# Attention batches written out with new places for logits and P·V, and expert weights split in place during the scatter

**Trace summary.** One profiled execution on the slowest core, in us unless ns is written; L12 is line 12 of the kernel. 1 busy time (PEld: TensorE's weight loads), 2 busy tenths in 40 slices (PEclk: granted clock), 3 DMA queues, 4 the chain that ended last, 5 costly groups with the idle time before them and its releaser, 6 DMA issues. The chain is left out here.

```text
span 1644.6 us, 34542 instructions
## 1 busy us (share of the span) xinstructions
PE 1420.3 (86%) x9809; PEld 917.8 (56%) x9810; DVE 994.5 (60%) x2264; ACT 765.6 (47%) x1577; POOL 694.3 (42%) x826
## 2 busy tenths in 40 slices
PE   3789998998998988998989967998853999999987
PEld 2445455545555545554555535554433888887776
DVE  5697766666776766766767646866555443444433
ACT  2365555554554554555545536110004555555544
POOL 3233433332441342343334222277774555555555
PEclk9699999999999999999999999999986999999999
DMA  8111111111111111111111111145561666665555
GB/s 261 62 58 60 55 56 57 56 59 60 49 56 56 60 57 45 60 59 58 59 57 57 45 39 59 52 141 193 182 217 43 101 95 99 96 102 96 94 92 77
DMA packets 134884, 134.88 MB, mean 82 GB/s; under 512 B 24128, under 2 KB 128320, under 8 KB 134720
## 3 DMA queue, kind: packets, MB, share of 16 engines
q1 hardware_dynamic: 108608, 96.96, 18.7%
q0 software_dynamic: 26112, 35.81, 12.8%
HBM read 34.49 MB, written 47.33 MB: 50 GB/s over the span
## 5 line engine op out<-in xcount | busy, mean ns | idle before, releaser
L654 DVE TENSOR_REDUCE mx<-score 128x1 f32<-128x384 f32 (+3 forms) x704 | 430.8, 638 | 223.2 <-PE score L536 210.2
L427 ACT ACTIVATE PR<-logit 128x512 f32<-128x512 f32 x640 | 368.1, 599 | 415.7 <-PE logit L558 413.3
L360 POOL TENSOR_SCALAR_AFFINE_SELECT PR<-PR 128x640 f32<-128x640 f32 (+2 forms) x384 | 178.6, 495 | 345.1 <-ACT PR L427 345.1
L535 PE MATMUL score<-KS,QS 96*128 96x128 bf16 (+3 forms) x1024 | 276.4, 314 | 46.5 <-issue 17.3
L1560 POOL DMA_INDIRECT out<-e_y,e_rows x136 | 210.6, 1549 | 173.2 <-issue 91.8
L558 PE MATMUL logit<-QS,KS 98*128 98x256 bf16 (+3 forms) x1024 | 243.1, 301 | 37.7 <-DMA QS<-nm 21.6
L535 PEld LDWEIGHTS score<-KS,QS 96*128 96x128 bf16 x1024 | 102.7, 100 | 213.2 <-DVE mx L654 103.5
L1449 PE MATMUL e_pu<-e_w,e_xT 128*128 x816 | 212.5, 396 | 0.0
L536 PE MATMUL score<-tri,identb 128*128 128x128 bf16 x1024 | 204.5, 227 | 0.0
L345 POOL TENSOR_TENSOR rem<-qf,part 128x512 f32<-128x512 f32 x64 | 74.3, 1160 | 294.4 <-ACT part L411 294.4
L571 PE MATMUL opsum<-PR,V_sb 128*32 128x512 f32 (+3 forms) x2048 | 190.7, 445 | 7.0 <-POOL PR L360 5.2
(11 more groups left out here) (156 smaller groups left out, 1957.0 us busy)
## 6 DMA issues: line engine op xcount, KB each, us to landing
QS<-part SPq DMA_DIRECT2D x384, 64.0 KB, 2.6
KS<-part SPq DMA_DIRECT2D x384, 64.0 KB, 2.6
e_rows<-sorted_rows SPq DMA_DIRECT2D x136, 129.0 KB, 2.6
out<-sums SPq DMA_DIRECT2D x16, 512.0 KB, 3.2
x_sb<-x SPq DMA_DIRECT2D x3, 2048.0 KB, 18.5
x_sb<-ew SPq DMA_DIRECT2D x12, 512.0 KB, 6.8
out<-e_y,e_rows POOLq DMA_INDIRECT x136, 3.9
x_sb<-x SPq DMA_DIRECT2D x4, 512.0 KB, 5.2
```

What stands on the lines that cost most here:

```text
L360: pool.affine_select(out=v, in_=v, compare_op=ALU.is_ge, fill=0.0, base=0, pattern=([[0, v.shape[1]]] if k < 2 else []) + [[1, P]], channe ...
L427: act.activation(PR[:, g % 2, (u - LAG) // 5, (u - LAG) % 5, :], logit[:, n % 2, :], ACT.Exp).then_inc(logit_free, 1)
L535: pe.matmul(out, QS[0:ROWS1, h, qt * P:(qt + 1) * P], KS[0:ROWS1, h, 0:cols], start=True, stop=False)
L654: dve.tensor_reduce(mx[:, g % 2, heads[0]:heads[0] + len(heads), qt], score[:, n % 3, 0:cols * len(heads)].rearrange("p (j k) -> p j k", k ...
```

**Timings so far.**

| what | value |
|---|---|
| time, median of 3 runs | 1653.43 us |
| time of the profiled execution | 1646.51 us |
| its span | 1644.6 us |
| PE busy | 1420.3 us (86%) |
| DVE busy | 994.5 us (60%) |
| ACT busy | 765.6 us (47%) |
| POOL busy | 694.3 us (42%) |
| PE busy, 60 to 960 us (attention) | 820.03 of 900 us |
| PE busy, 1075 to 1215 us (scatter) | 125.88 of 140 us |
| PE busy, 1215 to 1245 us | 3.43 of 30 us |
| PE busy, 1245 to 1645 us (experts) | 356.61 of 400 us |

**Computes.**

```python
def _L0_attn_ref(x, WQ, WK, WV, WO):          # x: 16 x 512 x 256, 16 heads of 16
    Q = jnp.einsum('bsd,hkd->bhsk', x, WQ)
    K = jnp.einsum('bsd,hkd->bhsk', x, WK)
    V = jnp.einsum('bsd,hkd->bhsk', x, WV)
    scores = jnp.einsum('bhqd,bhkd->bhqk', Q, K) / math.sqrt(d_k)
    scores = jnp.where(causal, scores, -jnp.inf)
    probs = jax.nn.softmax(scores, axis=-1)
    attn = jnp.einsum('bhqk,bhkv->bhqv', probs, V)
    return jnp.einsum('bhsv,hdv->bsd', attn, WO)

def _L0_ffn_ref(x, gate_w, w1, w2, w3, sw1, sw2, sw3, expert_bias):
    scores = jax.nn.sigmoid((xf @ gate_w.T).astype(jnp.float32))
    _, sel = jax.lax.top_k(scores + expert_bias[None, :], TOP_K)
    ...
    routed = xf[tok_idx] * scores_sorted[:, None]
    for e in range(NUM_EXPERTS):
        h = jax.nn.silu(routed @ w1[e].T) * (routed @ w3[e].T)
        out_r = out_r + jnp.where(m, h @ w2[e].T, 0)
    shared = jax.nn.silu(xf @ sw1.T) * (xf @ sw3.T) @ sw2.T
    return shared.at[tok_idx].add(out_r * scores_sorted[:, None])

x = x + _L0_attn_ref(_layernorm(x), ...)
x = x + _L0_ffn_ref(_layernorm(x), ...)
```

**Modification.**

- All 16 attention batches are written out, without a loop.
- The ten logit units of a step stand at places 4, 5, 6, 8, 9, 10, 12, 13, 15 and 16, where 15 and 16 are places 1 and 2 of the next step; their exponentials and the mask of the second pair move with them. The four P·V blocks of the step before all stand at place 5. The turn of the maxima is at place 12 instead of 13, and projection parts have other places.
- The experts' weights are loaded one piece at a time during the scatter, each into the block of `x_sb` whose tokens are done. ScalarE writes the high part over a used block of `big`, and VectorE the low part in place over the piece; both one round of the loop later. ScalarE, VectorE and SyncE have this part of the front written out; TensorE and GpSimd keep their loops.
- The splitting at the start of the last stage and TensorE's waits for it are gone.

```diff
 def batches(eng):
-    yield Batch(0)
-    yield Batch(1)
-    with eng.Fori(0, (NB - 4) // 2) as i:
-        yield Batch(2, i)
-        yield Batch(3, i)
-    yield Batch(NB - 2)
-    yield Batch(NB - 1)
+    for c in range(NB):
+        yield Batch(c)
...
 TASK_PLACES = (
-    (("OT", (2,)), ("Q0", (3, 4)), ("K0", (5, 7))),
-    (("OT", (3,)), ("Q1", (3, 4)), ("K1", (6, 7)), ("AT0", (9,)), ("AT1", (10,))),
-    (("OT", (1,)), ("V0", (1, 7)), ("V1", (8, 11))),
-    (("OT", (1,)), ("WO0", (1, 2)), ("WO1", (4, 7)), ("X0", (8,)), ("X1", (10,))),
+    (("OT", (2,)), ("Q0", (3, 6)), ("K0", (7, 9))),
+    (("OT", (2,)), ("Q1", (3, 6)), ("K1", (7, 9)), ("AT0", (10,)), ("AT1", (11,))),
+    (("OT", (1,)), ("V0", (2, 3)), ("V1", (8, 11))),
+    (("OT", (1,)), ("WO0", (2, 3)), ("WO1", (6, 7)), ("X0", (8,)), ("X1", (10,))),
 )
...
-LAG = 4
-TURN = 13
+TURN = 12
 MID_LAG = 3
-PLACES = LAG + U2
-PV_AT = (4, 6, 8, 10)
+PLACES = 14
+LOGIT_AT = (4, 5, 6, 8, 9, 10, 12, 13, 15, 16)
+PV_AT = {5: (0, 1, 2, 3)}
...
@@ attention, gpsimd
                 split = [t for t in tasks(b, g) if t[0] in "QK"]
+                if not (b.first and g == 0):
+                    mask_pair(*group_before(b, g), 1)
                 for t in split:
                     split_rem(b.next, t)
...
                 mask_pair(b, g, 0)
                 for t in split[1:]:
                     split_low(b.next, t)
-                mask_pair(b, g, 1)
+        mask_pair(Batch(NB - 1), NG - 1, 1)
...
@@ attention, tensor
-                    if u >= LAG:
-                        logit_unit(b, g, u - LAG)
+                    if before and u + PLACES in LOGIT_AT:
+                        logit_unit(*before, LOGIT_AT.index(u + PLACES))
+                    if u in LOGIT_AT:
+                        logit_unit(b, g, LOGIT_AT.index(u))
...
                     if before and u in PV_AT:
-                        pv(*before, PV_AT.index(u))
+                        for kb in PV_AT[u]:
+                            pv(*before, kb)
...
@@ front
+    T.ew = [nc.alloc_sbuf_tensor_at(n, [P, PIECES, KB * S], F32R, offset=at)
+            for n, at in (("ew_hi", T.big_at), ("ew_lo", T.x_at))]
...
         def weights(k):
 
-            sp.dma_start(dyn(x, k * BLK, BLK), ew_dram[bass.ds(k * P, P), :].rearrange("p (a n) -> p a n", a=BLK)).then_inc(T.w_in, 16)
+            sp.wait_ge(rows_ready, BLK * (k + 1))
+            sp.wait_ge(sum_ready, 2 * (k + 1))
+            sp.dma_start(x[:, k * BLK:(k + 1) * BLK, :],
+                         ew_dram[k * P:(k + 1) * P, :].rearrange("p (a n) -> p a n", a=BLK)).then_inc(T.w_in[k], 16)
...
+        def high(k):
+
+            act.wait_ge(T.w_in[k], 16)
+            act.wait_ge(up_full, 4 * (k + 1))
+            act.activation(T.ew[0][:, k, :], raw(k), ACT.Copy).then_inc(w_high, 1)
+
...
+        def low(k):
+
+            dve.wait_ge(w_high, k + 1)
+            dve.tensor_tensor(T.ew[1][:, k, :], raw(k), T.ew[0][:, k, :], ALU.subtract).then_inc(w_low, 1)
+
+        for j in range(ROUNDS):
             for u in range(ROUND + 1):
+                if (k := (j - 1) * (ROUND + 1) + u - 1) >= 0:
+                    low(k)
                 token_rows(j * (ROUND + 1) + u, u % 2, j * 2 + u // 2)
...
@@ experts
-                if not t.c:
-                    for who in range(2):
-                        pe.wait_ge(w_ready[who], made(NE, who))
...
-        act.wait_ge(T.w_in, 16 * PIECES)
-        for came, high, _ in pieces:
-            act.activation(high, came, ACT.Copy).then_inc(whigh_ready, 1)
...
-        low_parts(dve, 0)
...
-        low_parts(pool, 1)
```

More of the change, by code:

```diff
@@ L155, in two_before, with group_before @@
     return x, *whose(sb, k, x)
+def group_before(b, g):
+    return (b, g - 1) if g else (b.prev, NG - 1)
 def parts_at(b, g, u):
@@ L417, in evac, with exp_unit @@
                 act.activation(attnT[:, int(t[2]), :], src, ACT.Copy).then_inc(attnT_ready, 1)
+        def exp_unit(b, g, k):
+            n = g * U2 + k
+            act.wait_ge(logit_full, b.times(NG * U2, n + 1))
+            if k == 0 and not (b.first and g < 2):
+                act.wait_ge(o_full, b.times(NG, g - 1))
+            act.activation(PR[:, g % 2, k // 5, k % 5, :], logit[:, n % 2, :], ACT.Exp).then_inc(logit_free, 1)
         def step(b, g):
             for u in range(PLACES):
-                if u >= LAG:
[L422 to L427, removed]
+                if u + PLACES in LOGIT_AT and not (b.first and g == 0):
+                    exp_unit(*group_before(b, g), LOGIT_AT.index(u + PLACES))
+                if u in LOGIT_AT:
+                    exp_unit(b, g, LOGIT_AT.index(u))
                 for t in due(b, g, u):
@@ L446, in _ @@
                     root(1)
+        for place in LOGIT_AT:
+            if place >= PLACES:
+                exp_unit(Batch(NB - 1), NG - 1, LOGIT_AT.index(place))
         last = Batch(NB)
@@ L589, in _ @@
                 ahead = None if b.last and g == NG - 1 else (b, g + 1) if g < NG - 1 else (b.next, 0)
-                before = (b, g - 1) if g else None if b.first else (b.prev, NG - 1)
+                before = None if b.first and g == 0 else group_before(b, g)
                 for u in range(PLACES):
@@ L601, in _ @@
                     if before and u in PV_AT:
-                        pv(*before, PV_AT.index(u))
+                        for kb in PV_AT[u]:
+                            pv(*before, kb)
         last = Batch(NB - 1)
+        for place in LOGIT_AT:
+            if place >= PLACES:
+                logit_unit(last, NG - 1, LOGIT_AT.index(place))
         end = [(x, *whose(last, NG - 1, x)) for x in tasks(last, NG - 1)]
@@ L803, in shared @@
     sb = lambda name, shape, dt=F32: ctx.enter_context(nc.sbuf_tensor(name, shape, dt))
+    T.x_at = -(-nc.sbuf_base // 32) * 32
     T.x = sb("x_sb", [P, NT, D])
@@ L830 @@
 NBLK = NT // BLK
+PIECES = NE + NE // 2
 STRIP = 32
@@ L853, in flat @@
     return a.rearrange("p a b -> p (a b)")
+ROUNDS = (NBLK - APART) // ROUND
 def blocks(eng):
-    return first_apart(eng, (NBLK - APART) // ROUND)
+    return first_apart(eng, ROUNDS)
 def after(eng, semaphore, value):
@@ L873, in front @@
     x, mean, rstd = T.x, T.mean, T.rstd
-    big = sb("big", [P, NBLK * KB, S])
+    big = T.big
     gw = sb("gw", [P, KB, STRIP])
@@ L940, in front, with raw @@
     CREDIT2 = 2
+    w_high, w_low = sem("ew_high"), sem("ew_low")
+    T.ew = [nc.alloc_sbuf_tensor_at(n, [P, PIECES, KB * S], F32R, offset=at)
+            for n, at in (("ew_hi", T.big_at), ("ew_lo", T.x_at))]
+    def raw(k):
+        return x[:, BLK * k:BLK * k + BLK, :].rearrange("p a d -> p (a d)")
     block = ctx.enter_context(nc.Block())
@@ L966, in weights @@
         def weights(k):
-            sp.dma_start(dyn(x, k * BLK, BLK), ew_dram[bass.ds(k * P, P), :].rearrange("p (a n) -> p a n", a=BLK)).then_inc(T.w_in, 16)
+            sp.wait_ge(rows_ready, BLK * (k + 1))
+            sp.wait_ge(sum_ready, 2 * (k + 1))
+            sp.dma_start(x[:, k * BLK:(k + 1) * BLK, :],
+                         ew_dram[k * P:(k + 1) * P, :].rearrange("p (a n) -> p a n", a=BLK)).then_inc(T.w_in[k], 16)
         for i in range(APART):
             store(i, i % ROUND)
[L972 to L978, removed]
+        for j in range(ROUNDS):
+            for u in range(ROUND + 1):
+                if u:
+                    i = j * ROUND + (APART + u - 1)
+                    store(i, i % ROUND)
+                k = j * (ROUND + 1) + u
+                if k < PIECES:
+                    weights(k)
         sp.wait_ge(zeroed, 32)
@@ L1056, in _ @@
                 silu(i, m)
-        for j in blocks(act):
+        for j in range(ROUNDS):
             for u in range(ROUND):
@@ L1060, in _ @@
                     silu(j * ROUND + (APART + u), m)
+                if j:
+                    high((j - 1) * (ROUND + 1) + u)
+            if j:
+                high(j * (ROUND + 1) - 1)
     @block.tensor
@@ L1309, in _ @@
         gated(3)
-        for j in blocks(dve):
+        def low(k):
+            dve.wait_ge(w_high, k + 1)
+            dve.tensor_tensor(T.ew[1][:, k, :], raw(k), T.ew[0][:, k, :], ALU.subtract).then_inc(w_low, 1)
+        for j in range(ROUNDS):
             for u in range(ROUND + 1):
+                if (k := (j - 1) * (ROUND + 1) + u - 1) >= 0:
+                    low(k)
                 token_rows(j * (ROUND + 1) + u, u % 2, j * 2 + u // 2)
@@ L1317, in _ @@
                     gated(j * ROUND + i)
+        low(PIECES - 1)
         add(NBLK - 1, (NBLK - 1) % ROUND, (NBLK - 1) // ROUND)
@@ L1375, in experts @@
     done = sem("e_done")
[L1377 to L1389, removed]
+    w13 = [w[:, 0:NE, :].rearrange("p e (k n) -> p e k n", k=KB) for w in T.ew]
+    w2 = [w[:, NE:PIECES, :].rearrange("p e (a k d) -> p (e a) k d", a=2, k=KB) for w in T.ew]
+    x_high, h_high = sem("e_x_high"), sem("e_h_high")
     UP, BACK, DOWN = 1, 3, 4
@@ L1403, in tile @@
         return b if s.i is not None or 0 <= b.c < ST_TILES else None
```

(11 more changed lines are left out.)

**Effect.** Run time went down by 1.2%.

The changed kernel takes 1633.8 us (median of 4 runs, 1629.84 to 1640.58) against 1653.88 us for the kernel before (1653.0 to 1655.2). The ratio is 0.9882, with a 95% interval of 0.9848 to 0.9917: about 20 us faster, where 53 us were forecast, and outside the range of 1577 to 1623 us.

The account below looks back on a forecast made before the run. TensorE was taken to set the attention's pace, with only its idle time to gain. Jumps 30, new places 8 and earlier weight split 15 summed to 53 us, so 1653.4 - 53 = 1600 us, range 1577 to 1623 us.

Parts of the forecast that it names:

- the new places: Attention steps: two logit units moved into the next step leave more time after the turn; 8 us net gain, as an estimate.
- the run of P·V: Attention: P·V three places behind its last logit, its run starving ScalarE and VectorE for a while; no size of its own.
- The jumps of the loop: Attention loop: a batch with the jump back takes 6.0 us more; writing batches out removes five, 30 us.
- The split of the weights: Between scatter and experts: with weights split earlier, the first expert product starts at 1244.5 instead of 1259.73; 15 us go.
- the twelve splits would hide in the scatter: Scatter: twelve splits each by ScalarE and VectorE should hide, since GpSimd's issues set that stage's end; no cost counted.
- P·V's wait for its mask: Attention, strongest way to slower: 1 us in each of 63 steps, 63 us lost against 53 won, ending at 1663 us.
- only TensorE's idle time is to be had: Attention: TensorE sets the pace and the change removes none of its instructions, so gains can come only from its idle time.
- The wait of the logits for the maxima: Attention: more time between turn (place 12) and first logit (place 4) attacks these 15.9 us of waits.

**Why the prediction was wrong: two terms of the sum nearly held, the new places cost 23 us instead of giving 8.**

**The measured outcome and its main cause.** The change makes the kernel about 20 us faster and not 53 us, because the new places in the attention's steps take back 23 us of the 40 us that its other two parts give (28.6 and 11.7 us; the kernel before took 1653.88 us beside the changed kernel and 1650.92 us beside these runs, hence 20 us and not 17). With every place put back, batches still written out and weights still split in the scatter, the kernel took 1610.65 us against the changed kernel's 1633.8 us. Of the places, two groups cost: with the projection parts alone put back the kernel took 1619.08 us (14.7 us less), with the four P·V blocks alone, which the change puts in one run at place 5, spread over the step it took 1623.18 us (10.6 us less), and with both, the two late logits and the earlier turn kept, it took 1601.23 us (32.6 us less), which is 9.4 us under the kernel with all places old. Beside the run of P·V the late logits and the earlier turn give nothing: 1619.08 us with them and 1616.27 us without.

**The jumps of the loop: right in the main.** The prediction said that six turns of a loop cost five jumps of 6.0 us, 30 us. With all else equal (old places, weights split early), the loop took 1639.21 us and the written-out batches 1610.65 us, so 28.6 us. The 6.0 us came from one batch set against the shortest neighbour; the five batches with a jump take 60.8 us on average and the seven without one 56.2 us, which would have given 23 us, but part of these longer batches may be owed to the loop as well, and the run gave 28.6 us. The Trainium skill, in "Runtime: NRT & Kernel Launch", section "Instruction fetch mechanics", says that a taken branch outside the fetched window forces a fetch before execution goes on. The trace agrees so far: TensorE stands five times, 17.3 us in all, each time ended by nothing but issue, and the written-out kernel has none of these stops. That a fetch fills them no run shows.

**The split of the weights: right between the stages, wrong in what it would hide.** The prediction put the first product of an expert at 1244.5 us, 15 us earlier; it starts at 1243.96 instead of 1259.73 us. It also said that the twelve splits would hide in the scatter. This step failed, by a small amount: GpSimd's 128 scatter instructions took 1011 ns each instead of 970, 5.2 us more in all, and the scatter as a whole 5.6 us more. All of the 5.2 us stand in ten scatter instructions that were running when one of VectorE's splits ended; each ended 0.83 or 0.84 us after the split's end and took 1.03 to 1.96 us, where one without a split beside it takes 0.96 us as a rule and never more than 1.15. The split alone, with the old attention, gave 11.7 us of the 15 us. The Trainium skill, in "SBUF — State Buffer", section "SBUF: two separate sides", describes one port pair that VectorE and GpSimd lock against each other for a whole instruction, also where VectorE's instruction has two inputs in SBUF and GpSimd's reads SBUF. The trace agrees: the split has two such inputs, and these ten end at a fixed time after its end, wherever in it they began.

**The new places: the step that failed.** The prediction gave 8 us net for them, out of the 15.9 us in which the logits wait for the maxima; P·V's wait for its mask and the run of P·V it named as costs without a number, and the projection parts not at all. The term came out at -23 us. The premise failed too, that only TensorE's idle time is to be had. The table has the same 13 batches of each kernel, with the same 5462 matmuls, between two turns of the maxima; the falls are those of the granted clock to 1.2 GHz between 155 and 850 us.

| kernel | 13 batches, us | TensorE busy | standing | falls |
|---|---|---|---|---|
| before | 753.1 | 687.1 | 66.0 | 5 |
| written out, all places old | 720.6 | 675.9 | 44.7 | 1 |
| the same, with the run of P·V | 722.7 | 653.7 | 69.0 | 7 |
| changed | 740.7 | 650.7 | 90.0 | 10 |
| changed, P·V spread | 731.5 | 666.9 | 64.7 | 3 |
| changed, old projection parts | 726.6 | 648.2 | 78.5 | 5 |
| changed, P·V spread and old parts | 711.8 | 664.2 | 47.6 | 0 |
| the same, parts of Q, K and `attn` new | 740.5 | 666.1 | 74.4 | 0 |

The changed kernel has 36 us less of busy TensorE than the kernel before, and 24 us more in which it stands. The wait of the logits for the maxima did fall, from 15.9 to 0.7 us, as the prediction said; the first logit stays at place 4, and it is the turn's move from 13 to 12 that puts one place more between them. But the 9.4 us that the late logits, the turn at place 12 and P·V at 5, 7, 9 and 11 give over all places old are no shorter standing: TensorE stands 2.9 us longer there and is busy 11.7 us less. (The ends of matmuls are modelled in the profile, so the split between the two columns is less certain than their sum.) Two things made the term negative.

1. *The later parts of Q, K and `attn`, K's above all.* The change moves the second part of K from place 7 to place 9 in steps 0 and 1, and the second part of Q and the transposes of `attn` by one or two places. The prediction did not price this. These rows are of the changed kernel, where step 0 of a batch goes over into step 1:

```profile
242.40 0.42 DVE L695 CAST part<-rem 128x512 bf16<-128x512 f32 x1
242.85 0.28 DVE L685 TENSOR_SCALAR nm<-score 16x128 bf16<-16x128 f32 x1
...
245.02 1.37 DVE L695 CAST part<-rem 128x512 bf16<-128x512 f32 x1 [1.58 <-POOL rem L345]
```
```profile
243.84 1.15 POOL L345 TENSOR_TENSOR rem<-qf,part 128x512 f32<-128x512 f32 x1 [2.58 <-ACT part L413]
244.95 1.16 POOL L351 TENSOR_TENSOR part<-rem,part 128x512 bf16<-128x512 f32 x1
...
248.70 1.34 POOL L360 TENSOR_SCALAR_AFFINE_SELECT PR<-PR 128x640 f32<-128x640 f32 x3
```

   VectorE, in its fixed order, stands for 1.58 us until GpSimd has made K's remainder, then casts it in 1.37 us beside a subtraction of GpSimd; only then come the maxima of the next step. GpSimd has five entries of the timeline in a row there, and the last, the mask on which P·V waits, ends at 250.04 us, 7.2 us after the turn (242.85). The same place in the kernel with the parts old, P·V spread and all else new:

```profile
236.09 1.36 DVE L695 CAST part<-rem 128x512 bf16<-128x512 f32 x1 [0.88 <-POOL rem L345]
237.37 0.27 DVE L685 TENSOR_SCALAR nm<-score 16x128 bf16<-16x128 f32 x1
...
239.75 1.35 POOL L360 TENSOR_SCALAR_AFFINE_SELECT PR<-PR 128x640 f32<-128x640 f32 x3
```

   There the cast, as long, stands ahead of the turn, and the mask ends 3.7 us after it. So it is not the length of the cast that the late K brings (24 of 48 casts between 150 and 850 us take 1.36 us or more in the kernel before too), but its place behind the turn. With the parts of Q, K and `attn` alone put to the new places in this kernel, the cast is behind the turn again and the mask ends 7.2 us after it. TensorE's stops in one batch of the changed kernel (timeline of matmuls that had to wait):

```profile
173.12 0.28 PE L554 MATMUL score<-ident,mx 128*16 128x128 f32 x1 [1.86 <-DVE mx L671]
...
189.62 0.34 PE L546 MATMUL score<-KS,QS 96*128 96x384 bf16 x1 [0.88 <-DVE mx L671]
192.71 2.36 PE L582 MATMUL opsum<-PR,V_sb 128*32 128x512 f32 x32 [1.04 <-issue]
200.76 0.66 PE L509 MATMUL misc<-ident,attn 128*128 128x128 f32 x4 [0.74 <-ACT qf L411]
207.80 2.36 PE L582 MATMUL opsum<-PR,V_sb 128*32 128x512 f32 x32 [0.93 <-issue]
```

   The profile calls the stop before P·V "issue", but the mask of that step ended at 192.61 us (started 191.26, 1.35 us) and P·V started at 192.71. When only the parts of Q, K and `attn` were moved to the new places, in a kernel that had taken 1601.23 us, it took 1632.02 us. The wait before P·V was 25.4 instead of 8.2 us in 155 to 850 us, that of the transposes of `attn` for ScalarE 8.8 us instead of none, and nearly all of the loss is TensorE standing (74.4 against 47.6 us in the table), at the full clock. No run moved K's parts without Q's and those of `attn`; that K's are the main ones is read from the rows. The prediction had named the wait of P·V for its mask as the way to a slower kernel, at 1 us in each of 63 steps. It came at about 1 us, but in two steps of four: with the parts in their old places and the logits as late, it was 8.2 us instead of 25.4.

2. *The run of P·V.* The prediction said that it starves VectorE and ScalarE "for a while" and gave no number. The run takes 2.36 us, and at the end of the last step TensorE waits 1.86 us for the maxima: 32.6 us of waits at the turn in 155 to 850 us, 13.4 us when P·V is spread. What it costs in the changed kernel is the clock. Batches with the full granted clock take 55.8 us, less than the 56.2 us with P·V spread; but in eight of twelve the clock went down to 1.2 GHz for some 3.4 us soon after that stop, and these take 57.4 us, or 57.9 us where it fell a second time. Together the eight lose 13.8 us. In each pair of the table the kernel with the run has more falls than the one without it: 10 against 3, 5 against 0, 7 against 1. That the stop of 1.86 us brings the fall is not shown: it stands in every batch of the changed kernel and of the one with old projection parts, and most of the latter's batches have no fall; and with all places old but the run of P·V the clock fell seven times without such a stop (the longest wait for a bank there is 1.2 us, for the maxima 1.6 us).

**What stays open.** Moving the turn from 12 to 13 in the changed kernel made it 1648.76 us, though the turn was where TensorE waited longest; a stop shows where TensorE ran out of work, not which place to move. What makes TensorE less busy with late logits is not known, nor which of the three edits behind the 9.4 us gives them. The two costs do not simply add: 14.7 and 10.6 us one at a time, 32.6 us together. The new places of V and WO may help: with the late K and P·V spread, the 13 batches take 731.5 us with them and 740.5 us without, but the intervals of the two kernels overlap (0.9849 and 0.9883).

**What to carry to other kernels.**

A fixed order of places is a schedule for every engine: for each moved piece follow what the other engines make of it (copy, remainder, cast, mask) to the place where someone waits for that, and price it, even if the diff names it last. Count a saved jump by the difference of periods with and without it, not by the idle row alone: 17.3 us of idle were 28.6 us of time. When a change of several parts falls short, put the parts back one at a time and in pairs; here late logits, with the turn and P·V placed to suit, gave 9 us, hidden under two other moves that took 33 us, and with the run of P·V left in they gave nothing.

**What the runs showed of the hardware that was not expected.**

- A cast of 128 x 512 on VectorE took 0.42 us alone and 1.36 to 1.37 us beside a GpSimd subtraction of 1.16 us, and then ended 0.27 to 0.29 us after the subtraction's end, in 24 of 48 casts of the kernel before and of the changed one between 150 and 850 us.
- The other way round, a GpSimd scatter instruction of 0.96 us that ran when a VectorE subtraction of 1.22 us (128 x 1024, both inputs in SBUF) ended took 1.03 to 1.96 us and ended 0.83 or 0.84 us after it, ten times; an eleventh, begun only 0.03 us before the subtraction's end, took its 0.96 us.
- The granted clock fell to 1.2 GHz for some 3.4 us at a time although between 155 and 850 us TensorE never stood longer than 1.86 us in the changed kernel. After the same stop it fell in eight batches of twelve, 0.9 to 1.6 us after TensorE was back at work; one fall cost 1.6 us of a batch, a second in the same batch 0.5 us more.
- The four P·V blocks take 2.36 us in one run; as four runs apart they show 1.06, 0.85, 0.64 and 0.43 us, 2.98 us in all. The shorter busy time did not make a shorter batch.
